# Two buffers for the attention's x3, k and v and products, and a ring of three chunks for xl, with new instruction orders

## The chip, the cores and the metric

The kernel runs on one core of one Trainium2 chip. The core has five instruction streams that run at the same time and meet only through semaphores: TensorE (PE, with the weight load PEld), VectorE (DVE), ScalarE (ACT), GpSimd (POOL) and SyncE (SP), which here only issues DMAs. The metric is the device time of one execution in microseconds. Three runs of the kernel before took 489.06, 491.72 and 492.24 us; the median is 491.72.

## The reference, cut to what matters

The input is x with 8 x 512 tokens of 128 channels. A first layer is a recurrent mixer (RWKV): a layer norm, one product with `W_tm` to k, v and r, each mixed with the token before, then a recurrence over time with a running maximum, and a second, channel-mixing part. A second layer is a transformer block with a mixture of experts. Its attention runs over the *first* axis of its input, which is the batch of 8: each of the 512 positions attends among 8 vectors, with 16 heads of 8 channels.

```python
k = k * tmk + x_prev * (1.0 - tmk); v = ...; r = sigmoid(...)
y, new_state = _wkv(time_decay, time_first, k, v)      # recurrence over T, log-sum-exp state
x = x + r * y                                          # x2
xp = concatenate([x[:, -1:], x[:, :-1]], axis=1); xn = _layernorm(x, g2, b2)
kk = (xn @ W_cm) * cmk4 + xp4 * (1.0 - cmk4)
x = x + sigmoid(xn * cmr + xp * (1.0 - cmr)) * (square(relu(kk)) @ W_cp)
...
scores = einsum('tbhd,sbhd->bhts', q, k) * scale       # t, s run over 8
attn_out = einsum('bhts,sbhd->tbhd', softmax(scores), v).reshape(T, B, C) @ out_w.T + out_b
h = _layernorm(x + attn_out, ln1_g, ln1_b)
...                                                    # router, experts w1, gelu, w2, layer norm
```

Every token is worked by all eight experts in the kernel, and the ones that do not count are masked away.

## The kernel before, in words

The 512 time steps are cut into 8 chunks of 64 steps. A chunk holds 8 x 64 = 512 columns with the 128 channels on the partitions, so nearly every tile is 128 x 512 in float32. A chunk goes through four stages, which the names of the helpers give:

- `tm_*`, the time mix. `load_x(n)` on SP brings 512 tokens into `xtok` (one buffer: the load of chunk n waits for the norm and the transpose of chunk n-1). VectorE takes the statistics (`tm_stats`, L745) and the two norms (`tm_norm`, L826 and L828); TensorE transposes x and both norms (L1118); ACT copies the transposes to `xres`, `xl` and `z`; TensorE makes k, v and r; VectorE mixes them with the token before out of `xl` (`tm_k`, `tm_v`, `tm_r`, L838 to L854) and runs three scans over time (`tm_mscan` L863, `tm_d` L872, `tm_aa` L890), with POOL operations (`tm_am`, `tm_bm`, `tm_bb`, `tm_dl`, `tm_bv`, `tm_df`, and the carries between chunks `tm_kcarry`, `tm_dcarry`, `tm_aacarry`) and ACT's exponentials between; `tm_y` (L899 to L909) writes x2.
- `cm_*`, the channel mix: centring, norm, three partial products for each of four hidden blocks (`cm_hidden` L1190), VectorE's `cm_kk` and `cm_relu2`, the product `cm_mlp` (L1196), and `cm_xres`.
- `at_*`, the attention. `at_centre` and `ln_keep(j, "a")` put the centred input in `x3` (L589), `at_scale` multiplies it with the norm's factor (L923), `at_qmm` makes q, k and v (L1207), `at_qkv` copies k and v into `kv` (L634), `at_prod` writes eight products of q and k into `prod` (L970), `at_scores` and `at_sT` sum them over heads, then a softmax, `at_expand` (L1234) and `at_pv` (L1009), which writes the eight products of weights and v into the same `prod`; POOL adds them up in six steps (`at_add`, L426), `at_out` (L1242) projects, `at_y` (L1016) adds `x3`. Then a norm, `at_router`, `at_logits`, `at_route` and `at_mask`.
- `ex_*`, the experts: eight `ex_in` (L1265 and L1267), ACT's `ex_gelu` (L674), eight `ex_out` (L1276), a norm, the residual (POOL's `ex_out`, L442), a transpose, and the store.

The order of all work is written out by hand, one flat list of helper calls for each engine. An engine takes its list strictly in order, so an instruction that waits holds all that stand behind it. The lists interleave stages of several chunks. On TensorE's list there are also written waits such as `pe.wait_ge(s_kkm, 9)`: they protect a bank of PSUM until its earlier content has been read. Which of the eight banks holds which result is the table `HOME`, one digit for each chunk. `after(engine, s, count)` waits for a count if it is above zero; it protects a buffer from being overwritten.

What the buffers allow before: `ln_keep(j, "a")` may write `x3` only after `at_y(j-1)` has read it; `at_qkv(j, 1)` may write k only after all products of chunk j-1, and `at_qkv(j, 2)` v only after its last `at_pv`; `at_prod(j, i)` may write `prod` only after the last add and the output projection of chunk j-1. `xl` holds all 8 chunks. ACT has one table of functions active at a time; the helper `table` loads another (L484) where the next function in the list needs it, between exponentials and logarithms on the one hand and tanh and gelu on the other.

## Time and profile before

| | |
|---|---|
| median of three runs | 491.72 us |
| profiled execution, its own time | 491.11 us |
| span of the profiled execution, first to last instruction | 489.3 us |
| mean granted TensorE clock | 0.881 |
| busy: PE, PEld, DVE, ACT, POOL | 385.2, 213.6, 357.5, 316.2, 215.2 us |
| instructions | 5531 |

The span is the time in which the core's instructions ran; the profiled execution's own time is 1.8 us longer. Busy is time in which an engine worked on an instruction. The granted clock is the share of full speed that TensorE was given: 1.00 is 2.4 GHz and 0.50 is 1.2 GHz, and a value between is a mean over both.

### The profile page before, as it was taken

What the parts mean: (1) busy time and instruction counts of PE and PEld (TensorE: products, weight loads), DVE (VectorE), ACT (ScalarE), POOL (GpSimd) and SP (SyncE); (2) the same over time, 40 slices, a digit from 0 to 9 for tenths busy, and PEclk for the clock granted to TensorE, in tenths of its full rate; (3) what the DMA queues carried; (4) which work ended last, traced back from release to release, by engine and by line L of the source; (5) the groups of instructions that cost most, each with busy time, mean ns of one, the idle gap of its engine ahead of it and who ended that gap; (6) DMA issues with size and microseconds to landing.
All of it is one profiled execution on the core that took longest, in us unless ns stands there. A gap on an engine that the chain in (4) does not pass through costs nothing.

```text
span 489.3 us, 5531 instructions
## 1 busy us (share of the span) xinstructions
PE 385.2 (79%) x1642; PEld 213.6 (44%) x1642; DVE 357.5 (73%) x680; ACT 316.2 (65%) x522; POOL 215.2 (44%) x214
## 2 busy tenths in 40 slices
PE   1560637596827899979998899899899999997891
PEld 1230314252414456446644554454564564454531
DVE  4499987979887897997969868882998772852200
ACT  2255575875664669876787769668737866837542
POOL 1145444505493248442942493456356162354201
PEclk9955557779576999988998999999999999999695
DMA  7300000000000000000000000000000000001101
GB/s 224 117 21 0 21 1 24 0 21 0 1 1 22 0 1 0 2 0 23 22 1 1 1 1 22 2 0 21 1 1 1 1 21 0 1 0 23 23 0 43
DMA packets 10349, 8.18 MB, mean 17 GB/s; under 512 B 832, under 2 KB 9808, under 8 KB 10192
## 3 DMA queue, kind: packets, MB, share of 16 engines
q1 hardware_dynamic: 10320, 7.83, 5.8%
q8 instruction: 13, 0.21, 0.2%
q14 instruction: 16, 0.13, 0.1%
HBM read 5.73 MB, written 2.10 MB: 16 GB/s over the span
## 4 chain that ended last, share of the span: by engine, by line
PE 44%; DVE 12%; ACT 6%; issue 5%; POOL 3%; POOLq 0%; DVEq 0%; ACTq 0%
PE p L1276 8%; PE p L1265 8%; PE p L1234 5%; PE p L1190 3%; PE p L1267 3%; DVE prod L970 3%; PE p L1196 2%; PE p L1118 2%; PE p L1215 2%; POOL prod L426 2%; ACT L484 2%; PE p L1137 2%; PE p L1242 2%; DVE xltok L826 1%; PE p L1207 1%
## 5 line engine op out<-in xcount | busy, mean ns | idle before, releaser
L484 ACT ACT_TABLE_LOAD x65 | 83.4, 1283 | 1.9 <-PEq L1475 0.7
L426 POOL TENSOR_TENSOR prod<-prod 128x512 f32<-128x512 f32 (+1 forms) x48 | 73.2, 1539 | 22.5 <-DVE prod L1009 20.9
L1265 PE MATMUL p<-h,w 128*128 128x512 f32 x192 | 65.7, 478 | 2.2 <-ACT unmask L667 0.9
L674 ACT ACTIVATE he<-p,vec 128x512 f32<-128x512 f32 x64 | 42.8, 685 | 37.1 <-PE p L1276 25.6
L1276 PE MATMUL p<-he,wt 128*128 128x512 f32 x128 | 63.4, 600 | 0.3 <-ACT he L674 0.3
L1009 DVE TENSOR_TENSOR prod<-p,kv 128x512 f32<-128x512 f32 x64 | 40.1, 682 | 7.1 <-PE p L1234 7.0
L970 DVE TENSOR_TENSOR prod<-p,kv 128x1024 f32<-128x1024 f32 x32 | 37.2, 1215 | 8.8 <-ACT kv L634 8.8
L1265 PEld LDWEIGHTS p<-h,w 128*128 128x128 f32 x192 | 38.1, 204 | 11.5 <-issue 5.4
L1118 PE MATMUL p<-cst,xltok 128*128 128x128 f32 x32 | 7.8, 390 | 42.3 <-DVE ztok L828 42.3
L1234 PE MATMUL p<-attn,spread 128*128 128x512 f32 x128 | 40.7, 452 | 0.0
L1196 PE MATMUL p<-kk,wt 128*128 128x512 f32 x64 | 32.4, 606 | 0.0
L1276 PEld LDWEIGHTS p<-he,wt 128*128 128x128 f32 x128 | 23.0, 190 | 20.9 <-issue 12.6
L1234 PEld LDWEIGHTS p<-attn,spread 128*128 128x128 f32 x128 | 23.2, 195 | 14.3 <-issue 4.7
L1190 PE MATMUL p<-xg,wcm 128*128 128x512 f32 x96 | 28.3, 437 | 1.1 <-POOL xg L405 1.1
L944 DVE SCALAR_TENSOR_TENSOR kk<-kk 128x512 f32<-128x512 f32 x32 | 26.0, 826 | 0.5
L1267 PE MATMUL p<-unmask,pen 128*128 128x512 bf16 x64 | 25.9, 405 | 0.0
L1118 PEld LDWEIGHTS p<-cst,xltok 128*128 128x128 f32 x32 | 5.2, 197 | 47.1 <-issue 42.4
L1016 DVE SCALAR_TENSOR_TENSOR y<-p,bo_c,x 128x512 f32<-128x512 f32 x8 | 6.0, 750 | 26.7 <-PE p L1242 26.7
L939 DVE TENSOR_TENSOR kk<-p,xpk 128x512 f32<-128x512 f32 x32 | 21.4, 683 | 4.6 <-PE p L1190 4.3
L1056 DVE TENSOR_TENSOR fo<-fo,p 128x512 f32<-128x512 f32 x8 | 5.5, 684 | 25.8 <-PE p L1137 25.8
L1207 PE MATMUL p<-x,wt 128*128 128x512 f32 x48 | 23.5, 609 | 0.9 <-DVE y L923 0.8
L353 POOL TENSOR_TENSOR bx<-kx,mx 128x512 f32<-128x512 f32 x8 | 10.6, 1323 | 28.2 <-DVE mx L863 28.1
(198 smaller groups left out, 893.5 us busy)
## 6 DMA issues: line engine op xcount, KB each, us to landing
xtok<-x SPq DMA_DIRECT2D x16, 128.0 KB, 2.9
out<-otok SPq DMA_DIRECT2D x16, 128.0 KB, 2.5
prod<-setup_only SPq DMA_DIRECT2D x1, 1536.0 KB, 8.3
wt<-weights SPq DMA_DIRECT2D x1, 576.0 KB, 8.3
wt<-weights SPq DMA_DIRECT2D x1, 256.0 KB, 3.7
pen<-penalty_rows SPq DMA_DIRECT2D x1, 256.0 KB, 10.1
cst<-consts SPq DMA_DIRECT2D x1, 197.5 KB, 3.0
wt<-weights SPq DMA_DIRECT2D x1, 196.0 KB, 5.1
```

The costliest lines, as they stand in the source:

```text
L426: g.tensor_tensor(a, a, b, ALU.add).then_inc(s_add, 1)
L484: a.preload_act_table_set(functions)
L674: a.activation(he[:, e % 2, :], ps("pre", 8 * j + e)[:, :], ACT.Gelu, bias=V(f"be{e}")).then_inc(s_he, 1)
L970: v.tensor_tensor(prod[:, 2 * i:2 * i + 2, :].rearrange("p s (b t) -> p s b t", b=B), q, k, ALU.mult).then_inc(s_prod, 1)
L1009: v.tensor_tensor(v3(prod[:, s, :]), v3(ps("ex", 8 * j + s)[:, :]), val, ALU.mult).then_inc(s_pv, 1)
L1190: ins = t.matmul(ps("hid", 4 * j + f)[:, :], wcm2[:, wp, f * C:f * C + C], xg2[:, xp, :], start=(wp + xp == 0), stop=(wp == 1))
L1196: ins = t.matmul(ps("mlp", j)[:, :], wt[:, W_CP + f * C:W_CP + f * C + C], kk2[:, f, :], start=(f == 0), stop=(f == FF - 1))
L1207: t.matmul(ps(("q", "kq", "vq")[i], j)[:, :], wt[:, W_QKV + i * C:W_QKV + i * C + C], x3[:, :], start=True, stop=True).then_inc(s_qkvps, 1)
L1234: ins = t.matmul(ps("ex", 8 * j + s)[:, :], spread[:, s * 128:s * 128 + 128], attn[:, part, :], start=(part == 0), stop=(part == 1))
L1265: t.matmul(ps("pre", 8 * j + e)[:, :], w1[:, wp, e * C:e * C + C], h2[:, hp, :], start=(wp + hp == 0), stop=False)
L1267: t.matmul(ps("pre", 8 * j + e)[:, :], pen[:, e * C:e * C + C], unmask[:, :], start=False, stop=True).then_inc(s_pre, 1)
L1276: t.matmul(ps("moe", j)[:, :], wt[:, W_2 + e * C:W_2 + e * C + C], he[:, e % 2, :], start=False, stop=(e == E - 1)).then_inc(s_moe, 1)
```

## The change

Three kinds of edits. First, buffers: `x3`, `kv` and `prod` become two buffers each, used in turn by odd and even chunks, and the waits that protect them look back one chunk further. `xl` becomes a ring of three tiles, one for a chunk, each with the last column of the chunk before in its first column; ACT writes that column with a small copy of its own and `tm_xlT` waits until the tile's readers three chunks back are done. `xs` is gone: `cm_xs` adds into `xres` in place. Second, some waits are written out that the old order had made needless (`tm_zT`, `at_smax`, `at_y`). Third, the lists of all engines but SP and the table of banks are written anew, with the same helper calls in another order. No helper moves to another engine. The program is built with `dynamic_dma_scratch_size=1024`, a parameter that was at its default.

```diff
-        xl = sb("xl", [128, B, T + 1])
+        xl = [sb(f"xl_{i}", [128, B, TC + 1]) for i in range(3)]
...
-        x3 = sb("x3", [128, N])
-        kv = sb("kv", [128, 2, N])
-        prod = sb("prod", [128, B, N])
+        x3 = [sb(f"x3_{i}", [128, N]) for i in range(2)]
+        kv = [sb(f"kv_{i}", [128, 2, N]) for i in range(2)]
+        prods = [sb(f"prod_{i}", [128, B, N]) for i in range(2)]
...
-                after(pool, s_xres, j)
-                g.tensor_tensor(xs[:, :, :], xres[:, :, cols(0, j)], x2[:, :, cols(1, j)], ALU.add).then_inc(s_xs, 1)
+                g.tensor_tensor(xres[:, :, cols(0, j)], xres[:, :, cols(0, j)], x2[:, :, cols(1, j)], ALU.add).then_inc(s_xs, 1)
...
             def tm_xlT(n):
                 act.wait_ge(s_xlT, n + 1)
-                a.copy(xl[:, :, cols_tm(1, n)], v3(ps("xlT", n)[:, :])).then_inc(s_xlTe, 1)
+                after(act, s_x2, n - 2)
+                after(act, s_k, n - 1)
+                after(act, s_v, n - 1)
+                after(act, s_r, n - 1)
+                tile = v3(ps("xlT", n)[:, :])
                 if n == 0:
-                    a.copy(xl[:, :, 0:1], v3(ps("xlT", n)[:, :])[:, :, 0:1]).then_inc(s_prev0, 1)
+                    a.copy(xl[0][:, :, 0:1], tile[:, :, 0:1])
+                if n + 1 < NCH:
+                    a.copy(xl[(n + 1) % 3][:, :, 0:1], tile[:, :, TC - 1:TC])
+                a.copy(xl[n % 3][:, :, 1:TC + 1], tile).then_inc(s_xlTe, 1)
...
-                    after(act, s_y4, j)
-                    a.copy(x3[:, :], ln_src(j, st)[:, :]).then_inc(s_kept[st], 1)
+                    after(act, s_y4, j - 1)
+                    a.copy(x3[j % 2][:, :], ln_src(j, st)[:, :]).then_inc(s_kept[st], 1)
...
-                    after(act, s_prod, 4 * j)
+                    after(act, s_prod, 4 * j - 4)
                 elif i == 2:
-                    after(act, s_pv, 8 * j)
+                    after(act, s_pv, 8 * j - 8)
...
-                after(dve, s_add, 6 * j)
-                after(dve, s_ops, j)
+                after(dve, s_add, 6 * j - 6)
+                after(dve, s_ops, j - 1)
```

The pieces of the new lists that the prediction speaks of. VectorE, at the start and around the attention of the first two chunks:

```diff
-            tm_stats(0); setup_tm(); tm_q2(0); tm_vq(0); tm_norm(0); tm_stats(1); tm_k(0); tm_q2(1); tm_mscan(0)
-            tm_vq(1); tm_v(0); tm_norm(1); tm_r(0); tm_d(0); setup_cm(); setup_w2(); tm_stats(2); tm_k(1)
-            tm_mscan(1); tm_q2(2); tm_t12(0); tm_vq(2); setup_w1(); tm_aa(0); tm_d(1); tm_norm(2); tm_y(0)
+            tm_stats(0); setup_tm(); tm_q2(0); tm_vq(0); tm_norm(0); tm_k(0); tm_mscan(0); tm_v(0); tm_stats(1)
+            setup_cm(); tm_q2(1); setup_w2(); tm_vq(1); setup_w1(); tm_norm(1); tm_d(0); tm_r(0); tm_stats(2)
+            tm_t12(0); tm_k(1); tm_mscan(1); tm_q2(2); tm_vq(2); tm_aa(0); tm_d(1); tm_y(0); tm_v(1); tm_r(1)
+            tm_t12(1); tm_norm(2); tm_aa(1); tm_stats(3); tm_y(1); tm_q2(3); tm_k(2); tm_mscan(2); tm_v(2); tm_vq(3)
+            tm_r(2); tm_norm(3); cm_scale(0); tm_d(2); cm_gate(0); tm_stats(4); cm_kk(0, 0); cm_kk(0, 1)
...
-            at_pv(0, 6); at_pv(0, 7); tm_t12(4); tm_norm(5); tm_aa(4); at_y(0); cm_gate(2); at_scale(1)
+            cm_relu2(2, 1); at_alo(0); cm_kk(2, 2); cm_relu2(2, 2); at_scale(1); cm_kk(2, 3); at_pv(0, 0)
+            at_pv(0, 1); cm_relu2(2, 3); at_pv(0, 2); at_pv(0, 3); at_pv(0, 4); at_pv(0, 5); at_pv(0, 6)
+            at_pv(0, 7); cm_o1(2); cm_xres(2); at_prod(1, 0); at_prod(1, 1); at_prod(1, 2); at_prod(1, 3); tm_t12(4)
+            at_y(0); tm_norm(5); at_smax(1); at_sub(1); at_h(0); at_scale(2); tm_r(4); tm_stats(6); tm_aa(4)
```

POOL, at the start:

```diff
-            tm_bm(0); tm_am(0); tm_kcarry(0); tm_dcarry(0); tm_bb(0); tm_dl(0); tm_bm(1); tm_am(1); tm_kcarry(1)
-            tm_bv(0); tm_aacarry(0); tm_dcarry(1); tm_df(0); tm_bb(1); tm_dl(1); tm_bv(1); tm_aacarry(1); tm_bm(2)
+            tm_kcarry(0); tm_am(0); tm_bm(0); tm_dcarry(0); tm_bb(0); tm_dl(0); tm_kcarry(1); tm_am(1); tm_bm(1)
+            tm_bv(0); tm_df(0); tm_aacarry(0); tm_bb(1); tm_dcarry(1); tm_dl(1); tm_bv(1); tm_aacarry(1); tm_df(1)
+            cm_xs(0); tm_kcarry(2); tm_am(2); ln_parts(0, "c"); tm_bm(2); cm_xn(0); cm_xlo(0); tm_bb(2)
+            tm_dcarry(2); tm_dl(2); tm_kcarry(3); tm_am(3); tm_bm(3); tm_dcarry(3); tm_bv(2); tm_bb(3)
```

TensorE, from the last chunk's `at_expand` to its first expert (with the waits for banks):

```diff
-            at_expand(7, 5); pe.wait_ge(s_pv, 59); at_expand(7, 6); pe.wait_ge(s_pv, 60); at_expand(7, 7)
-            ex_out(6, 1); ex_out(6, 2); ex_out(6, 3); ex_out(6, 4); pe.wait_ge(s_pv, 61); ex_in(6, 5)
-            pe.wait_ge(s_pv, 62); ex_in(6, 6); pe.wait_ge(s_pv, 63); ex_in(6, 7); ex_out(6, 5); at_out(7)
-            ex_out(6, 6); ex_out(6, 7); pe.wait_ge(s_pv, 64); ln_var(7, "h"); ln_var(5, "e"); ex_transpose(4)
-            ln_spread(7, "h"); ln_spread(5, "e"); at_router(7); ln_var(6, "e"); pe.wait_ge(s_y4, 8); ex_transpose(5)
-            pe.wait_ge(s_kept["e"], 6); at_mask(7); ln_spread(6, "e"); pe.wait_ge(s_otok, 5); ex_in(7, 0)
+            pe.wait_ge(s_pv, 58); at_expand(7, 6); pe.wait_ge(s_maskt, 7); at_expand(7, 7); pe.wait_ge(s_pv, 59)
+            ex_in(6, 0); pe.wait_ge(s_pv, 60); ex_in(6, 1); pe.wait_ge(s_pv, 61); ex_out(6, 0); pe.wait_ge(s_pv, 62)
+            ex_in(6, 2); pe.wait_ge(s_pv, 63); ex_in(6, 3); ex_in(6, 4); ex_out(6, 1); ex_out(6, 2)
+            pe.wait_ge(s_pv, 64); at_out(7); ex_transpose(3); ln_var(4, "e"); pe.wait_ge(s_he, 52); ex_in(6, 5)
+            pe.wait_ge(s_he, 53); ln_var(7, "h"); pe.wait_ge(s_y4, 8); ex_in(6, 6); pe.wait_ge(s_kept["e"], 5)
+            ex_in(6, 7); ex_out(6, 3); ex_out(6, 4); ln_spread(7, "h"); ln_spread(4, "e"); ex_out(6, 5)
+            pe.wait_ge(s_otok, 4); at_router(7); ex_out(6, 6); pe.wait_ge(s_nrm["h"], 8); ln_var(5, "e")
+            ex_out(6, 7); ex_transpose(4); at_mask(7); ln_spread(5, "e"); pe.wait_ge(s_nrm["e"], 5); ex_in(7, 0)
```

And TensorE between the first mask and the first expert:

```diff
+            pe.wait_ge(s_qkv, 8); at_mask(0); pe.wait_ge(s_attn, 2); at_expand(1, 0); pe.wait_ge(s_qkv, 9)
...
+            cm_centre(3); pe.wait_ge(s_pv, 12); at_expand(1, 6); pe.wait_ge(s_pv, 13); at_expand(1, 7)
+            pe.wait_ge(s_pv, 14); ex_in(0, 0); pe.wait_ge(s_sq["c"], 4); pe.wait_ge(s_kept["c"], 4); ex_in(0, 1)
```

## Rows read from the trace of the kernel before

**Rows 1.** The page: busy time of each engine; TensorE's busy tenths in 40 slices.

```profile
PE 385.2 (79%) x1642; PEld 213.6 (44%) x1642; DVE 357.5 (73%) x680; ACT 316.2 (65%) x522; POOL 215.2 (44%) x214
...
PE   1560637596827899979998899899899999997891
```

**Rows 2.** Table of stretches: length, busy us of PE PEld DVE ACT POOL, clock, DMA.

```profile
24.00:72.00 48.00, 18.49 (x46) 9.03 (x46) 45.39 (x87) 28.95 (x46) 24.54 (x23) 0.58 0.04 11
72.00:168.00 96.00, 66.08 (x242) 36.47 (x242) 79.39 (x124) 60.81 (x99) 42.44 (x43) 0.77 0.03 9
168.00:312.00 144.00, 133.53 (x609) 73.99 (x609) 124.55 (x240) 109.98 (x182) 75.91 (x71) 0.96 0.03 6
312.00:432.00 120.00, 116.96 (x555) 65.69 (x552) 85.80 (x163) 83.77 (x136) 52.22 (x46) 1.00 0.02 5
...
445.80:457.50 11.70, 7.17 (x57) 5.24 (x57) 4.56 (x20) 8.55 (x18) 4.62 (x6) 0.74 0.11 25
457.50:475.40 17.90, 17.88 (x53) 9.31 (x54) 0.69 (x1) 7.97 (x12) 1.28 (x1) 0.89 0.07 15
```

**Rows 3.** Timeline of TensorE at the end: start us, us, what, [idle before].

```profile
440.17 1.05 PE L1265 MATMUL p<-h,w 128*128 128x512 f32 x3
...
441.10 1.04 PE L1265 MATMUL p<-h,w 128*128 128x512 f32 x3
...
443.07 1.02 PE L1242 MATMUL p<-prod,wt 128*128 128x512 f32 x2
...
457.52 1.62 PE L1265 MATMUL p<-h,w 128*128 128x512 f32 x3 [0.15 <-issue]
...
464.81 4.94 PE L1276 MATMUL p<-he,wt 128*128 128x512 f32 x10
```

**Rows 4.** Waits of VectorE, 312 to 456 us: total us, times, longest.

```profile
DVE y L1016 <- PE p L1242: 20.2, 4, 6.6
DVE prod L970 <- ACT kv L634: 8.0, 3, 4.7
```

**Rows 5.** Timeline of VectorE where chunk 1's attention begins.

```profile
153.51 0.75 DVE L1016 SCALAR_TENSOR_TENSOR y<-p,bo_c,x 128x512 f32<-128x512 f32 x1 [2.68 <-PE p L1242]
...
154.97 0.69 DVE L923 TENSOR_TENSOR x<-x,p 128x512 f32<-128x512 f32 x1
```

**Rows 6.** Waits of TensorE, 168 to 312 us.

```profile
PE p L1254 <- DVE mask L1049: 2.2, 1, 2.2
PE p L1247 <- POOL h L432: 2.1, 1, 2.1
```

**Rows 7.** Timeline of VectorE: the loads of chunks 1 and 4.

```profile
18.37 0.87 DVE L745 BATCH_NORM_STATS2 stats<-xtok 128x6 f32<-128x128 f32 x4 [6.71 <-DMA xtok<-x]
...
19.57 0.72 DVE L838 SCALAR_TENSOR_TENSOR kx<-xl,om,p 128x512 f32<-128x512 f32 x1
...
20.33 1.23 DVE L863 TENSOR_TENSOR_SCAN mx<-wrow,kx 128x520 f32<-128x520 f32 x1
...
71.62 0.34 DVE L828 TENSOR_SCALAR ztok<-xtok,mv,r 128x128 f32<-128x128 f32 x1
...
75.69 0.87 DVE L745 BATCH_NORM_STATS2 stats<-xtok 128x6 f32<-128x128 f32 x4 [2.94 <-DMA xtok<-x]
```

**Rows 8.** Groups by line and shape: busy us, mean ns, idle before and releaser.

```profile
L484 ACT ACT_TABLE_LOAD x65 | 83.4, 1283 | 1.9 <-PEq L1475 0.7
...
L353 POOL TENSOR_TENSOR bx<-kx,mx 128x512 f32<-128x512 f32 x8 | 10.6, 1323 | 28.2 <-DVE mx L863 28.1
...
L379 POOL TENSOR_TENSOR bvx<-bvx,vv 128x512 f32<-128x512 f32 x8 | 10.0, 1251 | 8.6 <-ACT bvx L546 8.5
```

**Rows 9.** Waits of POOL, 72 to 168 us.

```profile
POOL bx L362 <- DVE dx L872: 7.2, 1, 7.2
```

**Rows 10.** Attention's norm and its products: ns min/median/max, first and last start us.

```profile
L923 DVE TENSOR_TENSOR x<-x,p x8: 678/688/689, 105.6 to 409.5; 128x512 f32<-128x512 f32 x8
...
L1009 DVE TENSOR_TENSOR prod<-p,kv x64: 659/682/692, 131.4 to 436.8; 128x512 f32<-128x512 f32 x64
```

More of the change, by code:

```diff
@@ new lines, in _ @@
+            at_hlo(0); tm_aacarry(4); tm_df(4); cm_xs(3); at_add(1, 0); at_add(1, 1); at_add(1, 2); at_add(1, 3)
+            at_add(1, 4); ln_parts(3, "c"); tm_am(5); at_add(1, 5); tm_kcarry(5); tm_bm(5); cm_xn(3)
+            ln_parts(1, "h"); tm_dcarry(5); tm_bb(5); cm_xlo(3); tm_dl(5); at_h(1); at_hlo(1); tm_bv(5)
+            tm_aacarry(5); tm_df(5); cm_xs(4); ln_parts(0, "e"); tm_kcarry(6); tm_am(6); ln_parts(4, "c"); tm_bm(6)
+            at_add(2, 0); ex_out(0); at_add(2, 1); ln_parts(3, "a"); at_add(2, 2); at_add(2, 3); at_add(2, 4)
@@ L523, in tm_zT @@
                 act.wait_ge(s_zT, n + 1)
+                after(act, s_kps, n)
+                after(act, s_vps, n)
                 after(act, s_rps, n)
```

582 lines of the change are left out of this document (281 added, 301 removed).

## The prediction, made before the changed kernel ran

> **What bounds the kernel now.** I read the page first, for which engine is busy when [rows 1]. TensorE is the busiest engine over the whole (79%), but its row of slices shows three regimes: half empty up to the fourteenth slice, nearly full from there on, and thin at the very end. The table of stretches [rows 2] puts numbers on that. From 24 to 72 us TensorE works 18.5 of 48 us while VectorE works 45.4: VectorE is the bound. From 72 to 168 us TensorE has 66.1 of 96 and VectorE 79.4 of 96, so this stretch is VectorE with waits. From 168 to 432 us TensorE has 133.5 of 144 and then 117.0 of 120, so TensorE is the bound, and VectorE's idle time in it costs nothing. The end is different again: from 445.8 to 457.5 us TensorE works 7.2 of 11.7 us at a granted clock of 0.74, and after that it runs 17.9 us at 0.89. Both are means of time at 2.4 GHz (1.00) and at 1.2 GHz (0.50), and the fall follows on idle time of the engine.
>
> The third view is TensorE's timeline over that end [rows 3]. The output projection of the last chunk, `at_out(7)`, is issued at 443.07. The first expert of that chunk, `ex_in(7, 0)`, starts at 457.52. Between them stands the serial path y, norm, router, mask, 14.4 us long and on all engines, and TensorE has too little listed there to fill it.
>
> Then the waits that the single buffers make. VectorE waits 20.2 us for the output projection and 8.0 us for k and v between 312 and 456 us [rows 4], but that is where TensorE is the bound, so it buys nothing by itself. At the first chunks the pattern shows in order [rows 5]: y of chunk 0 starts at 153.51, after 2.68 us of waiting, and the norm of chunk 1 (`x<-x,p`) can only come at 154.97, because `ln_keep(1, "a")` may not overwrite `x3` before y has read it.
>
> **The change, part by part.** The amount of work is the same but for small things: the same helper calls stand in the lists of all engines, in another order.
>
> *End.* In the new TensorE list the stretch from `at_out(7)` to `ex_in(7, 0)` holds three `ex_in` (before: none) and five `ex_out` (before: two) of chunk 6, and the same kinds of small norm, router and mask work in nearly the same number. At full clock an `ex_in` takes 0.93 us (440.17 to 441.10) and an `ex_out` 0.9 us (10 matmuls in pairs in 4.94 us, with an issue gap inside) [rows 3]; I use 0.93 and 0.87. That is 3 x 0.93 + 3 x 0.87 = 5.4 us of work. The hole it fills: 11.7 us less 7.17 us at clock 0.74, which is 5.3 us at full clock, so 6.4 us are lost [rows 2]. So 5.4 of 6.4 us come back. With the hole closed the last chunk's experts should not start at a lowered clock: 17.9 us at 0.89 lose 2.0 us, of which I take 1.6. End: -7.0 us, bounds 0 and -8.4. It needs `at_out(7)` to come 5.4 us earlier. It can, if TensorE sets the pace in front of it, as it does (97% at clock 1.00 from 312 to 432 [rows 2]), and if the chain of chunk 7 no longer waits for chunk 6's y. It does not: `at_prod(j+1, 0)` stands ahead of `at_y(j)` for j = 0, 1, 2, 4, 5 and 6; only at 3 it stands behind.
>
> *Middle, 168 to 312 us.* TensorE idles 10.5 of 144 us and has a mean clock of 0.96 [rows 2]. The longest waits there are for the mask, 2.2 us, and for the router's input, 2.1 us [rows 6]: both ends of one chunk's serial path. With two chunks' attention open there is more to put between; the new list puts the eight `at_expand` of chunk 1 between the first mask and the first expert. I take -3.0 us, less than these two waits together, since new ones will appear; bounds +3 and -10.5.
>
> *Start, up to 168 us.* Here the new lists cost first. (a) `tm_k(0)`, the scan and `tm_v(0)` move ahead of `tm_stats(1)`, into 6.71 us of waiting for the chunk's load [rows 7]: -(0.72 + 1.23 + 0.72) = -2.7. (b) `xtok` has still one buffer. A chunk's load lands 3.7 us after the norm before it (71.96 to 75.69 [rows 7]); `tm_stats(2)` now follows its norm after one scan and one fused operation (1.95 us), `tm_stats(3)` after one scan (1.2): waits of 1.8 and 2.5 that were not there. `tm_stats(4)` gets a scan and two short operations, some 2.6 us, in front, so its 2.94 falls to about 1.1: -1.8. Behind the waiting statistics stands all of VectorE. (c) On POOL's queue `tm_bv(0)` stands behind `tm_am(1)` and `tm_bm(1)` in both lists, and so behind chunk 1's first scan; before, `setup_w1` lay on VectorE over that time, and now it comes earlier. So `tm_aa(0)` waits for two operations of 1.32 us (am has the shape of bm) and bv's 1.25 [rows 8], less two tiny ones in front of it: +3.0. Sum of (a) to (c): +2.8. (d) Against it stand the decoupled attention of chunk 1 (no wait for y of chunk 0, 2.68 us [rows 5]) and the channel mix of chunk 2 brought ahead of chunk 0's last products, which lies between work that waits. I set (d) at -2.8, so the start at 0; bounds +6 and -8, since VectorE has 16.6 us of idle time from 72 to 168 [rows 2] and half of it could go.
>
> *Small things at nothing.* The ring for `xl` adds one column copy per chunk on ACT, and the in-place `cm_xs` changes no size; ACT's 35% of idle time hides the copies [rows 1]. Counted from ACT's list, table loads go from 65 to 71: 6 x 1.283 = 7.7 us more on ACT [rows 8], also hidden, and +7.7 if all of them stood on the path. The bank table alone changes no cost but adds or drops waits in TensorE's list; it is in the bounds above.
>
> By the Trainium skill (ScalarE: Activation LUTs, Rules for kernel authors) one should finish one table set before switching and budget about 2.7 us for each switch. By that budget the six switches would be 16 us; this trace has 1.283 for the load, so the sum stands on that.
>
> Sum: the profiled execution took 491.1 us (span 489.3 and 1.8 around it). 491.1 - 7.0 - 3.0 + 0 = 481.1; the median of the runs is 0.6 above the profiled one, so I say 482.
>
> **The rivals.**
> *No difference, 490 us.* If `at_out(7)` is held at 443 us by products and POOL's adds rather than by TensorE, the moved experts only leave a hole ahead of it as large as the one they fill; the clock's 1.6 us stays. For it: the long row of waits for the output projection [rows 4]. Against it: TensorE was 97% busy in front of it. Chance 0.20.
> *The table loads count, 490 us.* 482 + 7.7: six more switches (the skill's rule speaks against them) lie on ACT where the channel mix and attention of three chunks meet, 72 to 168 us. Against it: ACT is idle 35% of the time [rows 1], and six loads in eight chunks are less than one in each. Chance 0.06.
> *The buffers are not used, 491 us.* Six of seven boundaries use them. Chance 0.03.
> *Slower, 499 us.* POOL's queue blocks at its head. The new list puts `tm_bv(2)` behind `tm_dcarry(3)`, and thus chunk 2's scan behind chunk 3's. What such a place costs is in the trace: POOL stood 7.2 us in one `bx<-dx` copy waiting for its scan [rows 9]. With the +2.8 of (a) to (c), and without (d) and the middle: 491.1 + 2.8 + 7.2 - 1.6 = 499.5. TensorE has no slack later to win it back. It decides where `at_scale(0)` comes: 105.6 us before [rows 10]; earlier than 103 us, this rival is out. Chance 0.16.
> *Much faster, 474 us.* The whole of the middle's 10.5 us goes: 482 - 7.5. Chance 0.08.
>
> **How the numbers follow.** The forecast case (477 to 487) has 0.47, and its time is the prediction. The range reaches from the much faster case to the slower rival's lower half: 472 to 497, leaving out about 0.04 below and 0.11 above. About 1% is what a measurement of this kernel can tell from no change, that is 486.8 to 496.6. Faster: 0.47 + 0.08, less the 0.01 of the forecast case above 486.8, is 0.54. Same: 0.20 + 0.06 + 0.03 + 0.01 = 0.30. Slower: 0.16.
>
> **What would show it.** Right: from `at_out(7)` to `ex_in(7, 0)` TensorE is busy over 85% at a clock near 1; the last product of chunk 7 starts at about 429 us (436.8 before [rows 10]); the norm of chunk 1's attention input no longer follows y of chunk 0. Start: waits of VectorE for the loads of chunks 2 and 3 of about 2 us each, and of `tm_aa(0)` for POOL of about 3. Wrong: a hole as long as before in TensorE's row between 430 and 460 us, or the fourteen thin slices growing to fifteen, or new waits of TensorE between 168 and 432 us above 18 us in sum.

## The result, and the profile after

The changed kernel takes **461.97 us** (median of four runs, 460.37 to 464.64); the kernel before took 490.88 us beside it (489.06 to 492.24). The ratio is 0.9416, with a 95% interval of 0.9386 to 0.9446. The forecast was 482 us with a range of 472 to 497: the direction was right, and the time lies 10 us below the range. The profiled execution of after took 461.22 us, with a span of 459.4 us.

The page after, first the busy time of the engines and then TensorE's busy tenths and granted clock in 40 slices (a slice is 11.5 us), and below them the clock line of before; [rows 1] has the other two of before:

```profile
PE 370.4 (81%) x1642; PEld 207.4 (45%) x1642; DVE 349.3 (76%) x680; ACT 320.6 (70%) x535; POOL 210.6 (46%) x214
...
PE   1524258457977889889999999999999999999881
...
PEclk9956576758989999899999999999999999999996
...
PEclk9955557779576999988998999999999999999695
```

TensorE has the same 1642 matmuls and is busy 14.8 us less: slow work at a low clock has become fast work. The thin slices end at about the tenth instead of the fourteenth, and the dip of the clock ahead of the end is gone.

The table of stretches says where. Its columns are the stretch and its length, then the busy time of PE, PEld, DVE, ACT and POOL, the granted clock, the DMA share and GB/s. Two stretches of before that [rows 2] does not split, and the drain at its end:

```profile
72.00:120.00 48.00, 36.25 (x134) 19.79 (x134) 40.17 (x65) 32.77 (x53) 18.84 (x21) 0.82 0.04 12
120.00:168.00 48.00, 29.83 (x108) 16.68 (x108) 39.23 (x60) 28.04 (x47) 23.59 (x24) 0.72 0.02 6
...
475.40:489.30 13.90, 3.05 (x20) 1.95 (x18) 0.69 (x1) 5.21 (x9) 1.71 (x2) 0.62 0.17 38
```

And after:

```profile
24.00:72.00 48.00, 18.96 (x58) 10.50 (x58) 39.00 (x82) 29.61 (x51) 19.40 (x22) 0.61 0.05 14
...
72.00:120.00 48.00, 33.77 (x108) 17.29 (x108) 40.66 (x63) 28.79 (x52) 21.67 (x22) 0.74 0.03 9
120.00:168.00 48.00, 39.02 (x184) 21.06 (x184) 46.65 (x98) 31.04 (x59) 24.03 (x23) 0.96 0.02 6
168.00:312.00 144.00, 136.13 (x635) 78.00 (x634) 133.10 (x231) 121.73 (x195) 82.68 (x79) 0.99 0.03 6
312.00:432.00 120.00, 118.29 (x562) 67.13 (x561) 75.43 (x164) 86.23 (x138) 55.31 (x49) 1.00 0.03 7
...
413.70:428.90 15.20, 13.74 (x81) 7.53 (x79) 4.31 (x21) 14.21 (x27) 4.66 (x6) 1.00 0.09 19
428.90:446.40 17.50, 17.43 (x71) 9.45 (x71) 1.38 (x2) 14.15 (x22) 3.01 (x3) 1.00 0.22 45
446.40:459.40 13.00, 2.23 (x17) 1.43 (x16) 0.69 (x1) 4.73 (x8) 1.72 (x2) 0.71 0.10 21
```

Busy time times granted clock is the work of TensorE in us at full speed; I call a difference between two kernels at the same moment a lead. By these rows after does 25.0 instead of 29.7 us of work from 72 to 120 (a loss of 4.7), then 37.5 instead of 21.5 from 120 to 168 (a gain of **16.0**), 134.8 instead of 128.2 from 168 to 312 (+6.6), and 118.3 instead of 117.0 to 432 (+1.3). From 72 us on that is a lead of 11.3 us at 168 and 19.2 at 432. What is missing to the 29.9 us of the two spans is the end. These sums are good to a few us: the whole adds up to 352.5 us of work before and 351.0 after in slices of 12 us, though the work is the same.

**Where TensorE stood in that stretch before.** TensorE's timeline of before, at 136 to 152 us (start us, us, engine line, operation, count, idle time ahead and what ended it):

```profile
136.42 1.15 PE L1234 MATMUL p<-attn,spread 128*128 128x512 f32 x4
149.82 1.08 PE L1118 MATMUL p<-cst,xltok 128*128 128x128 f32 x4 [12.26 <-DVE ztok L828]
...
151.56 1.06 PE L1242 MATMUL p<-prod,wt 128*128 128x512 f32 x1
```

It is one hole of 12.26 us. TensorE's list stands at the transposes of chunk 5, which wait for `tm_norm(5)` on VectorE, and behind them stand `at_out(0)` (L1242), the channel mix of chunk 2 and the attention of chunk 1. (`at_out(0)` itself also needs POOL's adds, which end at 145.94.) After, no hole of TensorE between 126 and 166 us is longer than 2.9 us. VectorE and POOL of before over the same time, and the first product of chunk 1 behind it:

```profile
142.32 2.37 DVE L826 TENSOR_SCALAR xltok<-xtok,mv,r 128x128 f32<-128x128 f32 x1
144.61 1.42 DVE L828 TENSOR_SCALAR ztok<-xtok,mv,r 128x128 f32<-128x128 f32 x1
145.95 1.21 DVE L826 TENSOR_SCALAR xltok<-xtok,mv,r 128x128 f32<-128x128 f32 x1
147.08 0.34 DVE L828 TENSOR_SCALAR ztok<-xtok,mv,r 128x128 f32<-128x128 f32 x1
...
164.33 4.60 DVE L970 TENSOR_TENSOR prod<-p,kv 128x1024 f32<-128x1024 f32 x4
...
136.88 9.06 POOL L426 TENSOR_TENSOR prod<-prod 128x512 f32<-128x512 f32 x6
145.91 1.17 POOL L379 TENSOR_TENSOR bvx<-bvx,vv 128x512 f32<-128x512 f32 x1
```

The first two operations of `tm_norm(5)` take 2.37 and 1.42 us instead of 0.34, while POOL is at the last of its six `at_add` of chunk 0 (136.88 to 145.94); the third takes 1.21 us beside POOL's next operation (145.91). The norm lasts 7.4 us. After, the new order gives VectorE the products of chunk 1, one input of which is in PSUM, over that time, and the norm behind them:

```profile
137.21 0.68 DVE L927 TENSOR_TENSOR x<-x,p 128x512 f32<-128x512 f32 x1
...
145.78 4.61 DVE L974 TENSOR_TENSOR prod<-p,kv 128x1024 f32<-128x1024 f32 x4
...
151.09 0.74 DVE L1023 SCALAR_TENSOR_TENSOR y<-p,bo_c,x 128x512 f32<-128x512 f32 x1
151.75 0.34 DVE L833 TENSOR_SCALAR xltok<-xtok,mv,r 128x128 f32<-128x128 f32 x1
...
139.77 9.65 POOL L424 TENSOR_TENSOR prod<-prod 128x512 f32<-128x512 f32 x6 [1.51 <-DVE prod L1014]
```

`at_scale(1)` (`x<-x,p`) now comes at 137.21, 13.9 us ahead of `at_y(0)`; before, it followed it, 154.97 after 153.51 [rows 5]. The first product of chunk 1 comes at 145.78 instead of 164.33, **18.5 us** earlier. The four products take 4.61 us beside POOL's adds, as they did before without them (4.60). The norm takes 3.0 us.

### The profile page after: what moved, and what is told of

It reads as the page before. It is cut to its first block, busy times and chain, and to the rows that moved or that the text cites. A ratio compares the mean times of both kernels' runs of the same rounds, so it can differ in the third digit from the quotient of the medians.

```text
span 459.4 us, 5554 instructions
## 1 busy us (share of the span) xinstructions
PE 370.4 (81%) x1642; PEld 207.4 (45%) x1642; DVE 349.3 (76%) x680; ACT 320.6 (70%) x535; POOL 210.6 (46%) x214
## 4 chain that ended last, share of the span: by engine, by line
PE 51%; DVE 11%; ACT 10%; issue 7%; POOL 6%; DMA 1%; POOLq 0%; SPq 0%; DVEq 0%; ACTq 0%
PE p L1284 10%; PE p L1273 8%; PE p L1198 5%; PE p L1242 5%; PE p L1204 4%; PE p L1215 3%; ACT L482 3%; PE p L1275 3%; PE p L1126 2%; DVE prod L974 2%; PE p L1145 1%; PE p L1135 1%; DMA xtok<-x 1%; PE p L1190 1%; PE p L1223 1%
## 5 line engine op out<-in xcount | busy, mean ns | idle before, releaser
L1273 PE MATMUL p<-h,w 128*128 128x512 f32 x192 | 64.0, 459 | 3.3 <-POOL h L435 2.0
L1284 PE MATMUL p<-he,wt 128*128 128x512 f32 x128 | 64.6, 604 | 0.4 <-ACT he L681 0.4
L1273 PEld LDWEIGHTS p<-h,w 128*128 128x128 f32 x192 | 35.0, 191 | 16.8 <-issue 12.4
L1242 PE MATMUL p<-attn,spread 128*128 128x512 f32 x128 | 36.1, 424 | 1.3 <-DVE prod L1014 1.1
L1198 PE MATMUL p<-xg,wcm 128*128 128x512 f32 x96 | 33.9, 497 | 2.6 <-POOL xg L403 2.6
L1126 PE MATMUL p<-cst,ztok 128*128 128x128 f32 x32 | 6.9, 353 | 33.3 <-DVE ztok L835 33.3
L1242 PEld LDWEIGHTS p<-attn,spread 128*128 128x128 f32 x128 | 23.1, 188 | 11.5 <-issue 3.4
L1198 PEld LDWEIGHTS p<-xg,wcm 128*128 128x128 f32 x96 | 20.7, 224 | 14.1 <-issue 6.5
L948 DVE SCALAR_TENSOR_TENSOR kk<-kk 128x512 f32<-128x512 f32 x32 | 24.1, 784 | 0.2
L435 POOL TENSOR_TENSOR h<-h 128x512 fp32r<-128x512 f32 x8 | 10.8, 1348 | 25.6 <-ACT h L664 25.5
L1126 PEld LDWEIGHTS p<-cst,ztok 128*128 128x128 f32 x32 | 4.8, 179 | 35.2 <-issue 27.9
```

The lines of the kernel that those rows point to most:

```text
L1198: ins = t.matmul(ps("hid", 4 * j + f)[:, :], wcm2[:, wp, f * C:f * C + C], xg2[:, xp, :], start=(wp + xp == 0), stop=(wp == 1))
L1242: ins = t.matmul(ps("ex", 8 * j + s)[:, :], spread[:, s * 128:s * 128 + 128], attn[:, part, :], start=(part == 0), stop=(part == 1))
L1273: t.matmul(ps("pre", 8 * j + e)[:, :], w1[:, wp, e * C:e * C + C], h2[:, hp, :], start=(wp + hp == 0), stop=False)
L1284: t.matmul(ps("moe", j)[:, :], wt[:, W_2 + e * C:W_2 + e * C + C], he[:, e % 2, :], start=False, stop=(e == E - 1)).then_inc(s_moe, 1)
```

## The experiments

All times are medians, with the ratio to the kernel before and its 95% interval; the kernel before took 490.7 to 491.5 us in these comparisons. Diffs of lists show calls, cut to the ones that moved. Several kernels came out slower than any time expected of them; it is said where.

**The buffers alone.** The changed kernel's buffers with the lists of before:

```diff
-        x3 = sb("x3", [128, N])          # kv, prod, xl likewise; lists unchanged
+        x3 = [sb(f"x3_{i}", [128, N]) for i in range(2)]
```

> The kernel before with only the buffers of the change: two of x3, of k and v and of the products, xl as a ring of three, the residual added in place. Every list of calls and the bank table are those of before. Theory 'buffers' (the second buffers took the waits away): the norm of chunk 1 no longer waits for y of chunk 0 and the same at every later chunk; 5 to 15 us faster than before, 476 to 486. Theory 'order' (the gain comes from the order of the lists, which the buffers only allow): the queues stand as before and each call still waits behind its neighbours; within 2 us of before, 489 to 493.

Measured: 490.21 us, 0.9991 (0.9976 to 1.0005). No difference. In its trace chunk 1 still waits: y of chunk 0 comes at 152.33, the first product of chunk 1 at 163.05. The old in-order lists do not use the new buffers. The ring for `xl`, the residual in place and the DMA scratch size are in this kernel too, so they bring nothing by themselves either.

**The new lists with one products buffer.**

```diff
-        prods = [sb(f"prod_{i}", [128, B, N]) for i in range(2)]
+        prods = [sb("prod", [128, B, N])] * 2
-                after(dve, s_add, 6 * j - 6); after(dve, s_ops, j - 1)
+                after(dve, s_add, 6 * j); after(dve, s_ops, j)
-            at_scores(6); at_out(5)
+            at_out(5); at_scores(6)
```

> The changed kernel with one buffer for the eight products in place of two (x3, k and v stay doubled); the lists are the new ones but for two neighbours of TensorE, the scores of chunk 6 and the output projection of chunk 5, which change places so that it can run. Theory 'the buffers carry the new order': chunk 1's score products stand ahead of y of chunk 0 on VectorE and now wait there for POOL's adds and the output projection of chunk 0 (151 us in place of 145.8), with all that stands behind them, and so at each of six boundaries; 475 to 490, and the start's lead of 12 us gone at 168 us. Theory 'the lists alone' (the gain is in the order, of which the products are a small part): 462 to 467.

Measured: 497.93 us, 1.0162 (1.0126 to 1.0198), 36 us above the changed kernel and 8 above the slowest time expected. Its waits of VectorE (total us, times, longest) name the reason, and one stretch of its table shows TensorE starved where it had been full:

```profile
DVE prod L983 <- PE p L1263: 34.3, 6, 7.5
...
312.00:432.00 120.00, 106.86 (x476) 58.86 (x475) 77.80 (x152) 76.85 (x119) 48.74 (x43) 0.91 0.01 3
```

L1263 is `at_out`: six chunks' products wait for it. The same lists are slower than before by 1.6% with one buffer and faster by 5.8% with two, so the gain belongs to neither edit alone.

**One buffer for k and v only.**

```diff
-        kv = [sb(f"kv_{i}", [128, 2, N]) for i in range(2)]
+        kv = [sb("kv", [128, 2, N])] * 2
-                    after(act, s_prod, 4 * j - 4)     # k; and v: s_pv, 8 * j - 8
+                    after(act, s_prod, 4 * j)         # k; and v: s_pv, 8 * j
-            at_qkv(2, 2); at_mask(0)
+            at_mask(0); at_qkv(2, 2)
```

> The changed kernel with one buffer for k and v in place of two; one pair of ScalarE's list changes places and seven tiles get another bank so that it can run. Theory 'the buffers carry the new order': the copy of v of the next chunk waits on ScalarE for the eighth product with v of the chunk before, ScalarE's queue stands, and the time is 467 to 480. Theory 'one of the buffers does it' (only the products' second buffer is used): 460 to 464.

Measured: 477.42 us, 0.9738 (0.9712 to 0.9764): 15 us above the changed kernel. The start is nearly as in the changed kernel (38.26 us busy at 0.93 from 120 to 168), the loss lies in 168 to 312 (129.39 at 0.92), and most of it in one stretch:

```profile
168.00:192.00 24.00, 16.23 (x38) 7.87 (x39) 13.11 (x17) 5.95 (x10) 9.44 (x6) 0.57 0.00 0
```

The changed kernel has 20.78 us at 1.00 there. ACT's copy of v of chunk 2 waits 17.6 us for the last product of chunk 1, which is the single buffer. But seven digits of the bank table and TensorE's waits moved too: six of the eight `at_expand` of chunk 1 now share one bank, and from 169 to 179 us each waits for the product ahead of it. So the 15 us are the price of buffer and banks together, and this run does not say what the buffer alone costs.

**Only the first boundary coupled.** The changed kernel, with chunk 1 ordered as one buffer forces it: products behind y of chunk 0.

```diff
# VectorE
-  at_scale(1); ...; at_prod(1, 0..3); tm_t12(4); at_y(0); tm_norm(5); ...; tm_r(4); tm_stats(6); tm_aa(4)
+  tm_t12(4); at_y(0); at_scale(1); tm_norm(5); tm_r(4); tm_stats(6); tm_aa(4); at_prod(1, 0..3)
# TensorE
-  at_expand(0, 1); at_qmm(1, 0); ...; cm_mlp(2, 3); at_qmm(1, 1); at_qmm(1, 2); at_centre(2); ...; at_out(0)
+  at_expand(0, 1); ...; cm_mlp(2, 3); at_centre(2); at_out(0); at_qmm(1, 0); at_qmm(1, 1); at_qmm(1, 2)
```

> The changed kernel with all its buffers, but at the first boundary in the order that one buffer would force: norm, qkv products and the four score products of chunk 1 stand behind y of chunk 0 on VectorE and behind the output projection of chunk 0 on TensorE; ScalarE's three operations of chunk 4 pass ahead of the qkv copies; one tile gets another bank. Prediction's step (d) (decoupling of chunk 1 worth 2.7 us): 463 to 466. Theory 'order that the buffers allow' (the decoupled attention is the larger part of the lead): 469 to 475. Theory 'collisions alone' (only what runs beside POOL's adds matters): the clamps of chunk 4 now stand under the adds again, 463 to 466.

Measured: 475.82 us, 0.9715 (0.9656 to 0.9773): 13.9 us above the changed kernel, a little above the 469 to 475 that the theory of the order gave. Three operations of ACT and one of POOL pass ahead with it, and one bank moves. Its row for the stretch that had gained most, its y of chunk 0 and its first product of chunk 1:

```profile
120.00:168.00 48.00, 30.91 (x114) 14.46 (x116) 39.91 (x70) 20.35 (x37) 20.17 (x18) 0.80 0.02 6
...
151.52 0.75 DVE L1032 SCALAR_TENSOR_TENSOR y<-p,bo_c,x 128x512 f32<-128x512 f32 x1 [1.95 <-PE p L1263]
...
160.81 4.59 DVE L983 TENSOR_TENSOR prod<-p,kv 128x1024 f32<-128x1024 f32 x4
```

30.91 x 0.80 is 24.7 us of work: 12.8 of the 16.0 us are gone, with one boundary of seven changed. y of chunk 0 is only 0.4 us later than in the changed kernel (151.09), though `tm_t12(4)` lies under the adds here; what is late is chunk 1, whose products come 15.0 us later. This order is one of several that a single buffer allows: it puts `tm_stats(6)` ahead of the products, which waits 2.9 us for its load, so a part of the 13.9 us may belong to that place.

**The hole filled with one buffer.** The kernel before, with chunk 2's channel mix ahead of the adds and of chunk 5's transposes (four banks moved):

```diff
# VectorE (TensorE and POOL likewise: cm_hidden, cm_mlp; cm_xn, cm_xlo)
-  at_pv(0, 7); tm_t12(4); tm_norm(5); ...; at_y(0); ...; cm_kk(2, 0); ...; cm_relu2(2, 3)
+  at_pv(0, 7); cm_kk(2, 0); ...; cm_relu2(2, 3); tm_t12(4); tm_norm(5); ...; at_y(0)
```

> The kernel before with all its single buffers and one move: the channel mix of chunk 2 (POOL's two operations, the eight of VectorE, the eight of TensorE) stands ahead of chunk 0's adds, of the norm of chunk 5 and of its transposes, as in the changed kernel; four tiles get another bank so that it can run. Theory 'order, TensorE': the 12.3 us in which TensorE stood at the transposes of chunk 5 (137.6 to 149.8 us) are filled; 5 to 9 us faster, 482 to 486. Theory 'collision' (VectorE's norm of chunk 5 took 7.4 us in place of 2.7 because POOL's adds ran beside it): the norm comes after the adds, takes about 2.7 us, and the gain is about 4 to 6 us, 485 to 487. Theory 'buffers': nothing without them; within 2 us of before.

Measured: 491.47 us, 1.0013 (0.9998 to 1.0028). No difference, though it did fill most of the hole: two of 3.5 and 3.4 us are left of the 12.26. Its VectorE and POOL:

```profile
144.34 4.54 DVE L952 SCALAR_TENSOR_TENSOR kk<-kk 128x512 f32<-128x512 f32 x2
...
157.18 0.75 DVE L1024 SCALAR_TENSOR_TENSOR y<-p,bo_c,x 128x512 f32<-128x512 f32 x1 [0.90 <-PE p L1255]
...
165.37 1.23 DVE L978 TENSOR_TENSOR prod<-p,kv 128x1024 f32<-128x1024 f32 x1 [1.45 <-ACT kv L637]
...
140.61 9.40 POOL L426 TENSOR_TENSOR prod<-prod 128x512 f32<-128x512 f32 x6
```

The norm is now clear of the adds, but `cm_relu2` is under them (2.27 us each instead of 0.78), and y of chunk 0 and the products of chunk 1 come no earlier than before (157.2 against 153.5, 165.4 against 164.3). From 120 to 168 us TensorE does 26.0 us of work instead of 21.5, and nothing of that is left at the end. Work done earlier on TensorE is only moved if the chain that releases the later work does not come earlier too. So the hole's 12.26 us were no price by themselves.

**Start and rest of the lists exchanged**, at 146 us of TensorE's time, and once at 200: before's lists up to there and the changed ones after it (two runs), and the changed lists first and before's after them (one run), all with the new buffers.

> The other half of that cut: the list of the kernel before for what it had begun by 146 us of its own trace, the changed kernel's order for the rest, with the buffers of the change; one tile gets another bank. Theory 'lead kept': the 7.4 us of the start are missing, 467 to 470. Theory 'later order' (the gain is made behind 146 us, the start only moves work about): 461 to 464. Theory 'buffers': as the changed kernel, 460 to 463.

> The buffers of the change in both halves; every engine's list is the changed kernel's for what it had begun by 146 us of its own trace, and behind that the list of the kernel before for all that is left. Where the new order gains: by TensorE's work at full clock (busy time by granted clock) the changed kernel is 7.4 us ahead at 144 us. Theory 'lead kept' (what is won at the start stays won): 482 to 485. Theory 'lead only counts with the later order' (the old order behind it waits for the same serial chains, whenever it begins): 487 to 491.

> As old_to_146, cut at 200 us: order of before up to there, that of the change behind it; six tiles get another bank. By TensorE's work at full clock the changed kernel is 7.2 us ahead at 204 us and wins 10.4 us more from 204 to 312 and about 11 us behind that. Theory 'by stages' (each stage's gain is its own): 467 to 471. Theory 'one early step' (all that comes later follows from chunk 1's attention being early): 480 to 490.

Measured: 472.78 us (0.9617; 0.9596 to 0.9638), 494.76 us (1.0065; 1.0031 to 1.0099) and 482.14 us (0.9815; 0.9786 to 0.9844). With the old start the changed kernel loses 10.8 us, about its lead at 168 (at most 470 us was expected); kept to 200 us, the old lists cost 20.2. The new start alone does not pay (494.76 us, where at most 491 was expected): the stretch from 168 to 312 has 133.47 us busy at 0.92. That run is weak evidence. A seam makes waits of its own, and this one cuts through chunk 1: one of its products comes at 146.81, the other three only at 164.25, behind y of chunk 0 (157.52), so chunk 1 is not decoupled in it.

**The norm put back under the adds.**

```diff
-  cm_xres(2); at_prod(1, 0..3); tm_t12(4); at_y(0); tm_norm(5); at_smax(1)
+  cm_xres(2); tm_t12(4); tm_norm(5); at_prod(1, 0..3); at_y(0); at_smax(1)
```

> The changed kernel with one move on VectorE: the clamps of chunk 4 and the norm of chunk 5 stand ahead of chunk 1's four score products, so that they run beside POOL's adds of chunk 0, as they did before the change. Theory 'collision': the norm of chunk 5 takes 5 to 8 us in place of 3.0, y of chunk 0 comes 2 us or more later, and the whole is 3 to 7 us slower, 465 to 469. Theory 'order, TensorE' or 'buffers' (the two engines do not disturb one another): the norm takes about 3 us, and since only neighbours change places the whole stays within 2 us, 460 to 464.

Measured: 467.82 us, 0.9539 (0.9507 to 0.9571): 5.9 us above the changed kernel. VectorE, with the first product of chunk 1, and POOL:

```profile
145.85 2.56 DVE L895 TENSOR_SCALAR bvx<-dl,vec 128x512 f32<-128x512 f32 x1
148.34 1.48 DVE L896 TENSOR_SCALAR alx<-dl,vec 128x512 f32<-128x512 f32 x1
...
152.80 4.60 DVE L983 TENSOR_TENSOR prod<-p,kv 128x1024 f32<-128x1024 f32 x4
...
139.84 9.70 POOL L424 TENSOR_TENSOR prod<-prod 128x512 f32<-128x512 f32 x6 [1.51 <-DVE prod L1023]
```

Here it was `tm_t12(4)` that met the adds: 2.56 and 1.48 us instead of 0.48 each, 3.1 us lost, and the norm behind it came after the adds and was hardly touched. y of chunk 0 is 6.2 us late (157.3), of which these 3.1 us are one half; the other is that the norm (3.1 us) now stands ahead of it. The products of chunk 1 are 7.0 us late. So this run shows the exclusion at work, but the 5.9 us are not its price alone.

**The exclusion by itself.** Two useless subtractions on POOL, put beside `tm_norm(2)`, where POOL idles in the changed kernel:

```diff
+  def extra(n, i):
+      pool.wait_ge(s_t12, n)
+      g.tensor_tensor(scr[i][:, :, :], wrow[:, :, :], wrow[:, :, :], ALU.subtract)
-  tm_dl(1); tm_bv(1)
+  tm_dl(1); extra(2, 0); extra(2, 1); tm_bv(1)
```

> The changed kernel with two useless operations more on POOL (a 128x520 subtraction into tiles that nobody reads), begun when the clamps of chunk 1 are done, so that they lie beside VectorE's norm of chunk 2, where POOL is idle from 49.8 to 55.3 us. Theory 'collision' (an operation of VectorE that reads and writes SBUF and one of POOL exclude one another): the eight operations of that norm take 0.33 us each but for one or two that take 1.2 or more, the norm lasts 3.5 to 4.7 us in place of 2.2, and since VectorE is the bound at the head the whole is 1 to 3 us slower, 463 to 465. Theory 'no collision': norm 2.2 us, whole within 0.7 us of the changed kernel.

Measured: 462.59 us, 0.9424 (0.9402 to 0.9446), no difference to the changed kernel. The stretch itself:

```profile
53.12 0.33 DVE L838 TENSOR_SCALAR xltok<-xtok,mv,r 128x128 f32<-128x128 f32 x1
53.38 1.07 DVE L840 TENSOR_SCALAR ztok<-xtok,mv,r 128x128 f32<-128x128 f32 x1
54.37 1.09 DVE L838 TENSOR_SCALAR xltok<-xtok,mv,r 128x128 f32<-128x128 f32 x1
55.38 0.34 DVE L840 TENSOR_SCALAR ztok<-xtok,mv,r 128x128 f32<-128x128 f32 x1
...
53.27 2.10 POOL L345 TENSOR_TENSOR scr<-wrow 128x520 f32<-128x520 f32 x2 [2.74 <-DVE alx L892]
```

One operation is stretched from 0.33 to about 1.08 us for each of the two POOL operations, and back at 0.34 when POOL is done. So the exclusion is real. The scan behind the norm hides most of it, as it had waited 1.95 us for POOL in the changed kernel anyway. But the norm also holds the one `xtok` buffer: the load of chunk 3 starts later and VectorE waits 2.77 us for it instead of 0.72. `at_scale(0)` is still 2.7 us late (100.79 against 98.06, 0.7 us of it from ahead of the norm) and chunk 1's first product 2.0 us (147.75); why only 0.6 us of this is left in the whole, within the spread of the runs, is open.

**The end.** The changed kernel with the experts of chunk 6 ahead of `at_out(7)`, as before:

```diff
-  ex_out(6, 2); at_out(7); ...; ex_in(6, 5); ln_var(7, "h"); ex_in(6, 6); ex_in(6, 7); ex_out(6, 3); ex_out(6, 4); ...; ex_out(6, 5)
+  ex_out(6, 2); ex_in(6, 5); ex_out(6, 3); ex_in(6, 6); ex_out(6, 4); ex_in(6, 7); ex_out(6, 5); at_out(7); ...; ln_var(7, "h")
```

> The changed kernel with the end undone: three ex_in and three ex_out of chunk 6 go back ahead of the output projection of chunk 7 on TensorE (and one gelu on ScalarE, three tiles get another bank). The prediction's step 'End' (5.4 us of work fill a hole, 1.6 us of clock): 5.4 to 7.0 us slower, 467 to 469, with a hole of TensorE between the output projection and the first expert of chunk 7 and a granted clock near 0.8 in it. Rival (the end is set by the serial path y, norm, router, mask and the drain behind it, so that the work lies beside it either way): within 2 us, 460 to 464.

> As tail_as_before (three ex_in and three ex_out of chunk 6 ahead of the output projection of chunk 7 again), but with the banks of the tail's tiles chosen so that the router of chunk 7 waits for no gelu, which cost 2.8 us in a row there. Prediction's step 'End', 7.0 us: 467 to 469. Theory 'the chain itself runs at the lower clock too' (y, norm, router and mask of chunk 7 pass over TensorE four times in the hole): 470 to 473.

Measured: 473.75 us (0.9659; 0.9619 to 0.9699) and, with a better choice of banks, 469.97 us (0.9594; 0.9559 to 0.9629). The first lies above the 469 expected; in it a wait of 2.8 us of the router for a bank was of my own making. The second, with single runs from 468.05 to 471.93, is the measure: **8.0 us** for the end.

**A hole in the middle.** The changed kernel, with `at_mask(5)` ahead of the eight `at_expand` of chunk 6 instead of behind them:

```diff
-  ln_spread(7, "a"); at_expand(6, 0); ...; at_expand(6, 7); at_mask(5)
+  ln_spread(7, "a"); at_mask(5); at_expand(6, 0); ...; at_expand(6, 7)
```

> The changed kernel with TensorE's transpose of chunk 5's mask put eight calls earlier, ahead of the eight expands of chunk 6, so that TensorE must stand about 2 us for VectorE's router in a stage where it is busy all the time; two tiles get another bank. It prices a hole of TensorE as the kernel before had at 213.5 us (2.2 us, and the clock half for about 6.5 us behind it). Theory 'hole and clock': 4 to 6 us slower than the changed kernel, 466 to 468, with slices at half clock behind the hole. Theory 'idle alone': 2 to 2.5 us slower, 463.5 to 464.5. Theory 'hidden': within 1 us, 461 to 463.

Measured: 467.09 us, 0.9492 (0.9437 to 0.9548), single runs from 462.7 to 468.93. The profiled run, the longest of the four, has the hole and its stretch:

```profile
368.43 0.58 PE L1275 MATMUL p<-ident,mask 128*16 128x128 bf16 x4 [2.01 <-DVE mask L1065]
...
360.00:380.00 20.00, 17.21 (x73) 10.93 (x72) 11.94 (x33) 8.16 (x17) 7.31 (x8) 0.74 0.00 1
```

2.8 us of idle time in 20 us, and a clock of 0.74 on the rest: 20 less 17.21 x 0.74 is 7.3 us lost, close to this run's 7.7 us above the profiled run of after, which has 20.00 us busy at 1.00 in the same stretch. The shortest of the four runs lost almost nothing, so a hole's price is not the same in every run.

**Other orders on the same buffers.** Four kernels with the new buffers, the decoupled chunk 1, and lists and banks of my own; the second has two `xtok` buffers as well.

> The buffers and bodies of the changed kernel with all lists and the bank table in yet another order, chosen so that VectorE's operations with two operands in SBUF keep clear of POOL's and TensorE stands less. Theory 'order' (what the changed kernel still loses before 168 us is order, as it was in the kernel before): 435 to 452, with more of TensorE's work done by 168 us than in the changed kernel (82 us at full clock). Theory 'dependences' (the head is bound by the chain of the time mix from chunk to chunk): 456 to 465.

> As lists_again, with a list of its own, and two buffers for the loaded chunk with a semaphore each, so that a chunk's load no longer waits for the norm of the chunk before it. Prediction's step (b) (VectorE waits 1.8 and 2.5 us for the loads of chunks 2 and 3, and all of it counts): 2 to 4 us faster than lists_again. Theory 'the order hides it': within 2 us of lists_again.

> The changed kernel with the same buffers, other lists on POOL, ScalarE, VectorE and TensorE and another bank table. What is kept: the four at_prod of chunk 1 stand ahead of at_y(0), chunk 2's channel mix lies inside chunk 0's attention, and t12(4) and norm(5) stand behind the products of chunk 1. What differs: at the start the scan steps of a chunk are spread more evenly between the gates of the channel mix, and the experts of a chunk lie more evenly between the serial paths. Theory A (the gain hangs on chunk 1's attention beside chunk 0's, and on holes closed): the work of TensorE at 168 us is at least that of the changed kernel (82 us at full clock) and the time 445 to 462 us. Rival B (the changed lists are near what these buffers allow, and another order opens other holes, as the last other order did with 475.7): 462 to 480 us.

> As lists_third (same buffers, other lists and bank table), but at_y(0) stands inside the products of chunk 1 (ahead of the last of the four), and the last two parts of chunk 2's channel mix stand beside these products instead of ahead of them. Theory A (chunk 1's products only have to be free of y of chunk 0, not all ahead of it): as lists_third within 5 us, 445 to 462 us, since only one product waits for at_out(0). Rival B (the order around these products decides by itself): the first product of chunk 1 comes earlier than 145.8 us and y(0) too, but the time is off from lists_third by more than 5 us, and 462 to 480 us if it opens other holes.

Measured, in this order: 475.69 us (0.9667; 0.9627 to 0.9707), 479.86 us (0.9755; 0.9729 to 0.9781), 464.02 us (0.9444; 0.9411 to 0.9478) and 464.65 us (0.9455; 0.9431 to 0.9479). The last two, in one of which y of chunk 0 stands inside the products of chunk 1, are 2 to 3 us above the changed kernel, so this gain isn't tied to one order. But the first two, both slower than anything expected of them, show that decoupling isn't enough: lists_again has the first product of chunk 1 at 148.39, but does less in the stretch from 120 to 168 (35.80 us busy at 0.92) and loses 13.7 us in all. None beat the changed kernel. The second `xtok` brought nothing here; its list was another too, so that isn't a clean test.

## Why the prediction was wrong, step by step

**Start, (d): the step that failed.** It stood at -2.8 us, the price of one wait of y of chunk 0 [rows 5]. From 120 to 168 us the rows give -16.0: idle time from 18.2 to 9.0 us, and a clock of 0.96 instead of 0.72 on the rest. The mechanism was the one named (chunk 1's attention freed of y of chunk 0, the channel mix of chunk 2 between): coupling that one boundary again cost 13.9 us. The size was wrong. I took the last link of the old chain, the 2.68 us that y of chunk 0 waited, for the price of the coupling. What the decoupling moved is all of chunk 1's attention behind it: its first product comes 18.5 us earlier. Three runs keep the changed kernel's order but for what stands ahead of this product: with it 2.0, 7.0 and 15.0 us later the whole takes 0.6, 5.9 and 13.9 us more. That is why the term should have been sized by where chunk 1's products land; it is not a law, as lists_again shows.

In the trace of before the sign of this was in reach: the hole of 12.26 us in TensorE's row, in a stretch where I had called VectorE the bound and looked no further. But the hole is a sign and not the cause, since filling it with one buffer gave nothing. The bound of -8 us for the start failed too (-11.3 by the rows): it took half of VectorE's idle time, while VectorE's *busy* time held waits as well, the operations stretched beside POOL's (the norm of 7.4 us instead of 3.0).

The Trainium skill (SBUF — State Buffer, Who interferes with whom) says that VectorE and GpSimd share a port pair as an exclusive lock, and that `tensor_scalar` forms, or operations with two inputs in SBUF, can be held by it. The trace agrees: 0.33 us became 1.07 beside one POOL operation and up to 2.37 beside the adds, while products with one input in PSUM kept their 1.15 us.

**Start, (a) to (c).** Forecast +2.8 of VectorE's time; TensorE's work is behind by 4.7 us by the rows from 72 to 120 (3.5 at 120 us in slices of 12 us). VectorE's waits after, 24 to 120 us:

```profile
DVE aax L894 <- POOL bvx L377: 7.1, 3, 2.8
DVE stats L752 <- DMA xtok<-x: 2.7, 2, 2.0
```

The wait for POOL was there, about 2.4 us at `tm_aa(0)` against 3.0, but it came three times (7.1 us in sum) where I had charged one. The longest, 2.76 us at `tm_aa(2)`, is the place that the rival *Slower* named, at 7.2. The new waits for loads were 2.7 us in sum where 4.3 were charged, and the old one of 2.94 us is gone where 1.1 of it was to stay. So these terms miss on both sides, and that their sum is near is in part luck.

**Middle.** Forecast -3.0, of idle time alone: it went from 10.5 to 7.9 us, -2.6. The rest of the 6.6 us is the clock, 0.96 to 0.99, which I had not priced. Before's row behind its mask wait of 2.17 us (at 215.72):

```profile
216.00:228.00 12.00, 12.00 (x46) 7.96 (x44) 10.03 (x19) 7.93 (x13) 2.56 (x2) 0.72 0.05 13
```

TensorE is busy throughout at 0.72, so 3.4 us are lost behind a hole of 2.2. I had left the clock out of this term, though its 0.96 stood beside the idle time. After has no wait of 2 us or more there but one of 2.1 for the channel mix's input.

**End.** Forecast -7.0, measured -8.0 by undoing it. The parts by the rows: the serial path's stretch lost 6.4 us before and 1.5 after; the last experts 2.0 and 0.1; the drain behind them 12.0 (13.90 less 3.05 x 0.62) and 11.4. The condition, that `at_out(7)` come earlier, held with much to spare: 413.65 instead of 443.07. The sum of leads leaves 10.7 us for the end; the 3 us between are within what the sums can tell, and stay unplaced.

**Small things.** 71 table loads, as counted; the lines of the chain give them 3% of the span against 2% before, so a few us may lie on the path. They were not tried by themselves.

**The rivals.** *Slower* fell as said: `at_scale(0)` came at 98.06, earlier than 103. *No difference* fell because `at_out(7)` was not held at 443 us, *buffers not used* and *the table loads count* by the time. *Much faster* had the right sign, but took its gain from the middle's idle time alone. **What would show it:** TensorE is 90% busy at clock 1.00 between `at_out(7)` and `ex_in(7, 0)`, `at_scale(1)` leads y of chunk 0, and the waits of the head are there, if not in the sizes given. The last product of chunk 7, expected at 429 us, came at about 407: the lead is there before the end begins. Of the 20 us between forecast and result the start is 11.3 and the middle 3.6; the rest is the stretch from 312 to 432 (1.3), the end, and what the sums can't place.

What stays open: how the start's gain divides between idle time, the exclusion and the clock, which come together with the one coupling; how much of the 13.9 us is the order I chose for that run; and what the second buffers of `x3` and of `kv` are worth by themselves.
